# Fewer gaps between the gathers of a recommendation tower, and a third bank for its transposes

## What was changed

GpSimd issues a memset behind each of the first 14 gathers, then behind gathers 15, 17, 19 and 21 (counted from 0) only: 18 memsets instead of 26. The order of the gathers stays. TensorE has three banks for turned blocks instead of two; the third is bank 5 of the candidates of the one-hot look-up, so it waits for all of those to be placed. While the first four blocks are turned, layer 1 of a block now follows behind the transposes of the next block, where before two blocks were turned and then two were multiplied.

```diff
--- before.py
+++ after.py
@@ -18,6 +18,8 @@
 
 
 SPACER = 448
+SPACED_ALL = 14
+LAST_CLOSE = 4
 
 
 BREAK_EVERY = 3
@@ -215,6 +217,8 @@
         REST = [k for k in range(KT) if k not in BOTH]
         TURNS = [(t, k) for k in BOTH for t in range(T)] + [(t, k) for t in range(T) for k in REST]
 
+        TURN_BANKS = [*turned, bank(5)]
+
         def pairs_done(t, m):
 
             return next(i + 1 for i, (n, t0, t1) in enumerate(PAIR_STEPS) if n == m and t0 <= t < t1)
@@ -259,16 +263,15 @@
                     out=emb[:, t, LARGE_PLACE[f] * D:(LARGE_PLACE[f] + 1) * D], out_offset=None, in_=tables[f],
                     in_offset=bass.IndirectOffsetOnAxis(ap=cols_i[:, c:c + 1], axis=0),
                 ).then_inc(gathered[t][f], 16)
-                at = (f * T + t) * SPACER
-                nc.gpsimd.memset(spacer[:, at:at + SPACER], 0.0)
 
             pool.wait_ge(cols_in, 16)
-            for f in range(EARLY):
-                for t in range(T):
-                    gather(t, f)
-            for t in range(T):
-                for f in range(EARLY, L):
-                    gather(t, f)
+            order = [(t, f) for f in range(EARLY) for t in range(T)]
+            order += [(t, f) for t in range(T) for f in range(EARLY, L)]
+            for i, (t, f) in enumerate(order):
+                gather(t, f)
+
+                if i < SPACED_ALL or (i % 2 and i < T * L - LAST_CLOSE):
+                    nc.gpsimd.memset(spacer[:, i * SPACER:(i + 1) * SPACER], 0.0)
 
         @block.vector
         def _(dve):
@@ -437,10 +440,13 @@
 
                 t, k = TURNS[i]
                 m = last_field(k)
-                if i >= 2:
-
-                    pe.wait_ge(feat_ready, i - 1)
-                into = turned[i % 2]
+                if i >= len(TURN_BANKS):
+
+                    pe.wait_ge(feat_ready, i - len(TURN_BANKS) + 1)
+                into = TURN_BANKS[i % len(TURN_BANKS)]
+                if i == len(turned):
+
+                    pe.wait_ge(emb_ready, T * len(rounds))
                 if (t, k) in SUMS:
                     pe.wait_ge(summed_first, SUMS.index((t, k)) + 1)
                     if k == LAST:
@@ -478,24 +484,24 @@
 
 
             stay_warm(WARM_LOOKED, turned[1])
-            for i, k in enumerate(BOTH):
-                for t in range(T):
-                    turn(T * i + t)
-                if i == 0:
+            both = T * len(BOTH)
+            for i in range(both + 1):
+                turn(i)
+                if i == 1:
 
                     pe.wait_ge(emb_ready, T * (EARLY_ROUNDS + 1))
                     pe.wait_ge(w1_in, 16)
                     pe.wait_ge(dense_in, 16)
-                for t in range(T):
-                    pe.wait_ge(feat_ready, T * i + t + 1)
-                    layer_1(t, k)
-
-            done = T * len(BOTH)
-            for i, k in enumerate(REST):
+                if i:
+
+                    pe.wait_ge(feat_ready, i)
+                    layer_1(*TURNS[i - 1])
+
+            done = both
+            for i in range(1, len(REST)):
                 turn(done + i)
                 pe.wait_ge(feat_ready, done + i)
-                if i:
-                    layer_1(0, REST[i - 1])
+                layer_1(0, REST[i - 1])
             done += len(REST)
             pe.wait_ge(feat_ready, done)
             layer_1(0, LAST)
@@ -567,7 +573,7 @@
                 t, k = TURNS[i]
                 rows = LAST_PAIRS if k == LAST else P
                 act.wait_ge(turned_ready, i + 1)
-                nc.scalar.copy(feat[0:rows, k, t * P:(t + 1) * P], turned[i % 2][0:rows, 0:P]).then_inc(feat_ready, 1)
+                nc.scalar.copy(feat[0:rows, k, t * P:(t + 1) * P], TURN_BANKS[i % len(TURN_BANKS)][0:rows, 0:P]).then_inc(feat_ready, 1)
 
             def layer_1_out():
```

## What the kernel has to compute

```python
e = stack([tbl_f[ids[:, f]] for f in range(32)], axis=1)   # (2048, 32, 16) fp32
z = sum(e[:, row, :] * e[:, col, :], axis=2)               # all 496 pairs row < col
h = concatenate([z, dense_ctx], axis=1)                    # (2048, 512)
h = maximum(h @ W_top1 + b_top1, 0)                        # 512 x 512
h = maximum(h @ W_top2 + b_top2, 0)                        # 512 x 256
y = h @ W_top3                                             # 256 x 1
```

## The kernel as it stood

| | before |
|---|---|
| time, median of 3 runs | 59.33 us (59.06 to 59.37) |
| the profiled execution: its time / its span | 58.8 / 57.0 us |
| spans of the eight cores | 55.8 to 57.0 us |
| busy: TensorE, VectorE, ScalarE, GpSimd | 46.8, 35.7, 17.6, 39.8 us |
| the chain that ended last, by engine | GpSimd 53%, TensorE 17%, DMA 11% |
| gathers (26) and their memsets (26) on GpSimd | 26.8 us and 12.7 us |
| a gather, from issue to landing | 2.3 us |

### One profiled run, no edit

The page is one execution under the profiler, slowest core; times in us unless marked ns, Lnnn a source line. Parts: engine busy times, 40 slices in busy tenths (PEclk is TensorE's granted clock), DMA queues, the critical chain, the costliest instruction groups (busy, mean ns, idle before and its releaser), DMA issues.

```text
span 57.0 us, 890 instructions; the slowest of 8 cores (55.8 to 57.0 us)
## 1 busy us (share of the span) xinstructions
PE 46.8 (82%) x315; PEld 40.1 (70%) x315; DVE 35.7 (63%) x77; ACT 17.6 (31%) x45; POOL 39.8 (70%) x57
## 2 busy tenths in 40 slices
PE   4957999999999940059999999999990699979960
PEld 1314799977779700059999999999980699939910
DVE  1059706374999819691799999999059967904100
ACT  1905995249698000003011010101143010434040
POOL 2028988888889988888898888889888983000000
PEclk9999965699999999965699999999999855999999
DMA  0569998999200000000000000000000000000000
GB/s 0 87 64 291 266 268 247 294 351 293 48 4 13 6 6 6 6 6 6 5 6 6 6 6 6 6 1 16 6 6 6 0 6 6 0 6 0 0 0 0
DMA packets 2956, 3.35 MB, mean 59 GB/s; under 512 B 707, under 2 KB 2056, under 8 KB 2952
## 3 DMA queue, kind: packets, MB, share of 16 engines
q1 hardware_dynamic: 2100, 3.07, 19.5%
q0 software_dynamic: 832, 0.21, 4.3%
q10 hardware_dynamic: 20, 0.02, 0.1%
HBM read 3.30 MB, written 0.00 MB: 58 GB/s over the span
## 4 chain that ended last, share of the span: by engine, by line
POOL 53%; PE 17%; DMA 11%; issue 7%; DVE 4%; ACT 2%; POOLq 2%; DVEq 0%
POOL emb L258 35%; POOL spacer L263 18%; PE wide L468 8%; DMA emb<-in_tbl,cols_i 6%; DMA cols_i<-in_ids_cols 5%; PE wide L462 4%; PE turned L453 3%; DVE prod L314 2%; DVE prod L324 2%; POOLq L111 2%; PE wide L475 1%; PE turned L475 1%; ACT h L613 1%; ACT feat L570 0%; ACT y L616 0%
## 5 line engine op out<-in xcount | busy, mean ns | idle before, releaser
L258 POOL DMA_INDIRECT emb<-in_tbl,cols_i x26 | 26.8, 1032 | 7.0 <-issue 4.1
L314 DVE TENSOR_TENSOR prod<-emb 128x320 f32<-128x320 f32 (+24 forms) x43 | 21.7, 541 | 7.3 <-DMA emb<-in_tbl,cols_i 5.8
L453 PE MATMUL turned<-consts_sb,prod 128*128 128x128 f32 (+1 forms) x104 | 14.5, 304 | 6.3 <-DVE prod L314 4.3
L453 PEld LDWEIGHTS turned<-consts_sb,prod 128*128 128x128 f32 (+1 forms) x104 | 13.8, 197 | 6.9 <-DVE prod L314 4.8
L263 POOL MEMSET spacer<- 128x448 f32 x26 | 12.7, 488 | 0.0
L412 PE MATMUL wide<-tbl_sb,onehot 128*128 128x128 f32 (+1 forms) x76 | 12.5, 324 | 0.0
L412 PEld LDWEIGHTS wide<-tbl_sb,onehot 128*128 128x128 f32 x76 | 11.2, 220 | 1.2 <-issue 0.8
L305 DVE COPY_PREDICATED wide<-bits,wide 128x128 f32<-128x128 int32 (+7 forms) x17 | 7.1, 450 | 4.4 <-PE wide L412 2.3
L462 PE MATMUL wide<-feat,w_sb 128*128 128x128 f32 x64 | 8.1, 277 | 0.4 <-ACT feat L570 0.4
L462 PEld LDWEIGHTS wide<-feat,w_sb 128*128 128x128 f32 x64 | 7.5, 192 | 0.5 <-ACT feat L570 0.5
L570 ACT COPY feat<-turned 128x128 f32<-128x128 f32 (+1 forms) x8 | 2.1, 265 | 16.5 <-PE turned L453 14.8
(11 more groups left out here) (33 smaller groups left out, 18.7 us busy)
## 6 DMA issues: line engine op xcount, KB each, us to landing
w_sb<-in_w SPq DMA_DIRECT2D x1, 1024.0 KB
tbl_sb<-in_small_tbl SPq DMA_DIRECT2D x2, 256.0 KB
w_sb<-in_w SPq DMA_DIRECT2D x1, 512.0 KB
tbl_sb<-in_small_tbl SPq DMA_DIRECT2D x1, 480.0 KB
emb<-in_tbl,cols_i POOLq DMA_INDIRECT x26, 2.3
tbl_sb<-in_small_tbl SPq DMA_DIRECT2D x1, 192.0 KB
tbl_sb<-in_small_tbl SPq DMA_DIRECT2D x1, 160.0 KB
consts_sb<-in_consts SPq DMA_DIRECT2D x1, 69.5 KB, 3.4
```

Source lines behind the costliest of these rows:

```text
L258: nc.gpsimd.indirect_dma_start(out=emb[:, t, LARGE_PLACE[f] * D:(LARGE_PLACE[f] + 1) * D], out_offset=None, in_=tables[f], in_offset=bass. ...
L314: return nc.vector.tensor_tensor(prod[:, t0:t1, r:r + m, :], a, b, ALU.mult)
L453: last = nc.tensor.matmul(into[0:rows, 0:P], src[:, d, :] if terms > 1 else summed[:, :], ident, is_transpose=True, start=(d == 0), stop=( ...
```

## Timing with the edit

New time over old: 0.986, so faster.

The changed kernel takes 58.58 us (median of 13 runs, 58.03 to 60.6 us) against 59.34 us before (13 runs beside them): ratio 0.986, 95% interval 0.982 to 0.990. It is faster by 1.4%, or 0.8 us; 56.7 us had been forecast, with a range of 55.8 to 58.6 us, at whose upper end the measured time lies.

What follows compares the result with a forecast made beforehand. From about 42 us the gathers on GpSimd were taken to bound the kernel; 1.92 us of TensorE idle and 1.1 us of clock made 3.0 us, less 0.4 us for slower gathers: 56.7 us, range 55.8 to 58.6 us.

Steps and rivals of the forecast that it cites:

- Tile 1's block 2 starts at 42.79 us and saves 1.92 us: TensorE's transposes of that block, starting at 44.71 us after 1.92 us of idle, lose this whole wait.
- A removed gap gives 0.49 us: GpSimd: each memset taken out saves its 0.49 us; four ahead of the gather VectorE awaits at 41.80 us give 2.0 us.
- 3.4 us had been counted: GpSimd: the last gather has seven removed gaps ahead of it, 3.4 us in all.
- run through: VectorE loses its later 1.1 us of waits for gathers too; its last reduction ends near 47 instead of 49.8 us.
- TensorE is free at 42.79 us: TensorE becomes the limit of the stretch before tile 1's block 2, free at 42.79 us, which saves 1.92 us.
- The clock stays up, 1.1 us more: Without the idle, tile 0's sixteen layer-2 matmuls on TensorE, 3.11 us, should run like tile 1's, 2.02 us.
- Gathers without a gap cost 0.4 us in all: GpSimd: 0.4 us taken off the 3.0 us saving for gathers that get slower without a gap.
- The way to a slower kernel: Back-to-back gathers stall on GpSimd or land later; at 0.6 us for each of seven, 60.1 us; slower by over 0.5%: 0.10.
- The third bank and the new order give nothing: Both move work where TensorE has no idle time, so they were given no saving.

## Afterwards

### Why the prediction was wrong

**The main cause of the outcome.** The kernel became 1.4% faster (58.58 us after 59.34 us) because eight memsets no longer hold the gathers back. With GpSimd's part of the change alone, the eight memsets gone and TensorE as before, the median core took 54.9 us, as in the whole change, and the kernel 58.54 us beside 58.89 us before; with TensorE's part alone the median core took 56.6 us, as before, and the kernel 58.94 us. The last gather starts at 43.7 us instead of 46.1 us on the median core, the last reduction on VectorE ends at 48.2 instead of 49.8 us. Why it gained 0.8 us and not 2.6 us is seen best in a later set of runs, in which the core spans of both kernels are on record (59.12 us before and 58.37 us after; the spans are means of 19 and 11 executions). The median core went from 56.6 to 54.9 us, so 1.7 us; 0.9 us of the forecast are missing there, because tile 1's block 2 came forward by less than was forecast and the clock had nothing to give back on most cores. The slowest core went from 57.3 to 56.6 us only: another 1.0 us is missing because one or two cores of one die, which set the time, got a new wait of up to 2 us when gathers stand close together.

**"Tile 1's block 2 starts at 42.79 us and saves 1.92 us": the step that failed.** On the median core of the profiled executions its transposes start at 44.2 us instead of 44.9 us. Both things that they need come later than forecast: VectorE's products, and TensorE itself.

**"A removed gap gives 0.49 us": the term behind the late products, which was mis-sized.** A gather right behind another has 0.27 to 0.30 us of issue in place of 0.17 us, so a gap gives about 0.39 us. On core 5 the four gaps ahead of gather 22 gave 1.0 us and not 2.0 us. On the median core the way from gather 14 to the last one fell from 19.4 to 17.0 us, 2.4 us where 3.4 us had been counted and 0.4 us taken off. VectorE still waits 0.4 to 0.8 us at a time for the gathers at 40 to 43 us, so it doesn't run through, and its last reduction ends near 48 us, not near 47 us. With GpSimd's part alone this is what binds: TensorE then waits 0.7 to 1.0 us for these products on the cores without a late copy.

**"TensorE is free at 42.79 us": read from one core.** That was core 5, the slowest. Before the change ScalarE copied tile 0's block 3, behind whose copy TensorE has one layer 1 left, at 41.0 us on core 5 and at 43.3 us on core 3, where TensorE had next to no idle time before tile 1's block 2:

```profile
43.07 1.95 PE L462 MATMUL wide<-feat,w_sb 128*128 128x128 f32 x16
...
45.08 1.14 PE L453 MATMUL turned<-consts_sb,prod 128*128 128x128 f32 x8
```

The eight cores idled 0.06 to 1.92 us there, so seven had less than 1.92 us to win. And the new order takes some of it back: in the whole change TensorE is free at 43.7 to 44.6 us on all cores but core 5, with GpSimd's part alone at 42.9 to 43.8 us. A block's transposes now follow after one layer 1 and not after two, and near 32 us TensorE then waits 0.3 to 0.8 us for VectorE's products on four cores (1.9 us near 30 us on a fifth). With no memset from gather 14 on, VectorE's last reduction did end near 47 us, and the undisturbed die still took 54.0 to 54.7 us, since TensorE began that block only at 43.4 to 44.2 us.

**"The clock stays up, 1.1 us more": it came on core 5, and no other core had it to win.** On core 5 the granted clock from 44.7 to 50.6 us rose from 0.71 to 1.00, and the sixteen layer-2 matmuls fell from 3.11 to 2.05 us. The Trainium skill (TensorE: Matmul & The Clock Gate, What's actually happening) gives two states, 1.2 and 2.4 GHz, the lower one after idleness. Core 5 agrees, as its 3.11 us came behind 1.92 us of idle time. But the other seven cores ran these matmuls in 1.95 us before the change too, core 1 behind 1.81 us of idle time:

```profile
44.58 1.14 PE L453 MATMUL turned<-consts_sb,prod 128*128 128x128 f32 x8 [1.81 <-DVE prod L324]
45.56 1.95 PE L468 MATMUL wide<-h,w_sb 128*128 128x128 f32 x16
```

After the change core 5 idled 1.32 us, behind the late copy, at a full clock. So idle time alone doesn't tell which core pays, and the 1.1 us were a loss of that one core in that execution. What six of the other cores had to win instead, and the forecast didn't count, is a wait for the last reduction: 0.7 to 0.9 us ahead of the last transpose. On core 0, whose last reduction ended at 50.36 us, it stood before the change as

```profile
50.46 0.29 PE L453 MATMUL turned<-consts_sb,summed 128*112 128x128 f32 x1 [0.88 <-issue]
```

and on no core after it.

**"Gathers without a gap cost 0.4 us in all": the hazard was looked for in the wrong place.** The way to a slower kernel had been put as gathers that stall on GpSimd or land late. On GpSimd they lose 1.0 us of the 3.4 us, as said above. What close gathers do besides is to hold up TensorE and its counts on one die. In the profiled execution of the changed kernel core 5's copy of tile 0's block 3 started 1.9 us late, and its span was 56.8 us where the median was 55.05 us. The changed kernel left core 5 or core 7 the longest in 13 of its 14 listed executions, and in the later set core 1 or core 3 in all 11. With no memset from gather 14 on the lateness grew until the kernel took 63.76 us, with four cores at 54.0 to 54.7 us and the slowest at 62.0 us. With the last four memsets back it went (0.4 us at most, and early), and the cores came within 0.8 us of each other; the time, 58.02 us beside 58.89 us before, is a gain of the same size or a little more, as the last gathers come later on every core.

**"The third bank and the new order give nothing": right for the time.** TensorE's part alone has a ratio of 1.001 (0.998 to 1.005). The two were not tried apart from each other. That the new order costs up to 0.8 us of TensorE's time near 32 us did not show, because VectorE's products were late as well.

**What stays open** is by what path close gathers hold up TensorE. The lateness grows as the gaps go, and every late start is on the die whose semaphore records are thinned (756 to 885 a core against over 1,040), but records are thinned there before the change too, with nothing late. That a backlog of some kind builds up and drains would fit with it: four close gathers behind spaced ones made 0.4 us, the same four behind close pairs up to 2 us. This is argued, not shown. The Trainium skill (NOTIFIC — the notification-queue block, section 7.1) says that the block that writes the profiler's records holds its producers back when its internal queue fills, and names an engine throttled by it as a possibility. No row here shows such a hold, and as that section has it in place of a lost record, it wouldn't by itself explain the thinned ones. Every execution here was recorded in that way, the timed ones too, as each lists the spans and clocks of its cores; so it isn't known whether the late counts, or the one-die cost, exist where nothing is recorded. Nor is it known why TensorE is hit and VectorE is not, or whether another filler than a memset would keep the counts on time as well.

### What to carry to other kernels

Read the slack that a change is to use up from all cores, not from the slowest one: the slowest core may be the one with the most idle time to win, and another core then sets the end. Before taking a filler out of a stream of indirect DMAs, price the operation with its neighbour gone: here seven gaps of 0.49 us gave 2.4 us and not 3.4 us. And compare the spread of the cores' spans before and after, over many executions: when the median core gains 1.7 us and the slowest 0.7 us, the rest of the gain is in a wait that only some cores have.

### What the hardware showed unexpectedly

- With the gaps between gathers taken out TensorE, an engine that has no part in them, can be slowed: blocks of 16 transposes broke into pieces with holes of 0.6 to 1.0 us, and ScalarE idled 9.4 us ahead of a copy (2.4 us ahead of such a copy in the changed kernel, on a core that isn't late).
- This falls on the cores of one die, cores 5 and 7 on one chip and cores 1 and 3 most on another, and it grows steeply: 58.4 us with 18 memsets, 63.8 us with 14, on the same chip.
- It doesn't start with the clock: on core 5, 1.9 us late, the granted clock was 1.00 through the stretch, and in the slowest kernel core 1 had its first holes at a full clock, which fell to 0.50 only at 41.8 us.
- What stands ahead of a gather sets the issue that it pays: 0.17 us behind a memset, 0.27 to 0.30 us behind another gather.
- TensorE can idle for much the same time and keep its clock or lose it: behind 1.81 us core 1 ran sixteen matmuls in 1.95 us, behind 1.92 us core 5 took 3.11 us.
